# Target blocks ranked by their edges, and the front part of layer 1 made inside layer 0's loop over groups

### Which function is being tuned?

```python
def reference(x, src, dst, edge_type_8, L0_gnn_conv_weights, L0_gnn_attn_l, L0_gnn_attn_r, L0_gnn_h_bias, L1_gnn_basis, L1_gnn_comp, L1_gnn_loop_w, L1_gnn_h_bias, L1_gnn_ln_gamma, L1_gnn_ln_beta):
...
        feat_all = jnp.einsum('ni,rhid->rnhd', inputs, conv_weights)
        feat_src_e = feat_all[edge_type, edge_src]
        feat_dst_e = feat_all[edge_type, edge_dst]
        el = jnp.sum(feat_src_e * attn_l[edge_type], axis=-1)
        er = jnp.sum(feat_dst_e * attn_r[edge_type], axis=-1)
        e = jax.nn.leaky_relu(el + er, negative_slope=LEAKY_SLOPE)
        m = jax.ops.segment_max(e, edge_dst, num_segments=N_NODES)
        ex = jnp.exp(e - m[edge_dst])
        denom = jax.ops.segment_sum(ex, edge_dst, num_segments=N_NODES)
        alpha = ex / denom[edge_dst]
        h = jax.ops.segment_sum(alpha[..., None] * feat_src_e, edge_dst, num_segments=N_NODES)
        h = h.reshape(N_NODES, OUT_FEAT) + h_bias
        return h
...
        W = jnp.einsum('rb,bio->rio', comp, basis)
        h_all = jnp.einsum('ni,rio->nro', node_feats, W)
        msgs = h_all[src, edge_types]
        agg = jax.ops.segment_sum(msgs, dst, num_segments=node_feats.shape[0])
        rgcn_out = agg + node_feats @ loop_w + h_bias
        h = jax.nn.gelu(rgcn_out + node_feats, approximate=False)
        mu = jnp.mean(h, axis=-1, keepdims=True)
        var = jnp.mean(jnp.square(h - mu), axis=-1, keepdims=True)
        return (h - mu) * jax.lax.rsqrt(var + LN_EPS) * ln_gamma + ln_beta
    h = jnp.maximum(_layernorm(x, axis=-1), 0.0)
    x = x + _L0_gnn_ref(h, ..., src, dst, edge_type_8)
    h = jnp.maximum(_layernorm(x, axis=-1), 0.0)
    x = x + _L1_gnn_ref(h, src, dst, edge_type_8, ...)
    return x
```

### What does the change do?

The blocks 0 to 28 are ranked on the chip by their number of edges, the smallest first; block 29, the partial one, stays last. Chunks are laid out in that order, and block numbers for loads and stores are read from a table on the chip. With this order the block of rank r is complete when group r + 4 is done. In the loop over groups, VectorE then finishes that block (division, bias, skip, norm), ScalarE applies the norm, TensorE transposes it, and one iteration later TensorE makes its table rows in four quarters and its product with the loop weights together with the bias and the block itself, which go to ACC. These products take float32 operands as they are, 8 matmuls of 512 columns and some smaller ones for a block, in place of split ones. SyncE loads the block of x, stores the new block to a buffer in HBM and the four quarters to the table. Blocks of rank 27, 28 and 29 follow after the loop. Layer 1's loop no longer has the product with the loop weights, and the output is stored block by block.

```diff
--- before.py
+++ after.py
...
+    w1d = nc.dram_tensor("w1d", [128, 2, 2048], F32).ap()
+    xn = nc.dram_tensor("xn", [NB, 128, D], F32).ap()
+    tab1p = tab1.rearrange("(q r) f -> q (r f)", r=NREL)
...
+        W1 = over("w1", [128, 2, 2048], F32, x_at)
+        ST1 = over("st1", [128, 4, 512], F32, x_at + 16384)
+        XB = over("xb", [128, 2, D], F32, x_at + 24576)
+        HT = over("ht", [128, 2, 128], F32, x_at + 26624)
+        LWS = over("lws", [128, 2, D], F32, x_at + 27648)
+        HB0 = over("hb0s", [128, D], F32, x_at + 29696)
+        HB1 = over("hb1s", [1, D], F32, wex_at)
...
+        def finished_in(g):
+
+            return g - 4
...
+        def quarter_bank(j):
+
+            return PB[2 + j % 2]
+
+        def block_rows(e, engine, r, t):
+
+
+            if r == NB - 1:
+                return t[full:full + min(128, t.shape[0] - full)]
+            at = nc.values_load_multi_w_load_instructions(
+                nbi[0:1, r:r + 1], engines=[engine], min_val=0, max_val=(NB - 2) * 128, skip_runtime_bounds_check_because=
+                "the table of ranks holds the numbers of blocks 0 to NB - 2, times 128")[1]
+            return t[bass.ds(at[0], 128)]
...
+            def load_block(r):
+
+                if r > 1:
+                    sp.wait_ge(s_h, NB + r - 1)
+                    sp.wait_ge(d_xn[r % 2], 16 * (r // 2))
+                t = block_rows(sp, SYE, r, x)
+                sp.dma_start(XB[0:t.shape[0], r % 2, :], t).then_inc(d_xb[r % 2], 16)
+
+            def store_block(r):
+
+                sp.wait_ge(s_xn, r + 1)
+                sp.dma_start(xn[r], XB[:, r % 2, :]).then_inc(d_xn[r % 2], 16)
+
+            def store_table(r):
+
+                t = block_rows(sp, SYE, r, tab1p)
+                for j in range(4):
+                    sp.wait_ge(s_ev, moved(r, j))
+                    sp.dma_start(t[:, 512 * j:512 * j + 512], ST1[:, j, :]).then_inc(d_st[j], 16)
...
+                r = finished_in(g)
+                if 0 <= r and g < NG - 1:
+                    store_block(r)
+                    if r:
+                        store_table(r - 1)
+                    load_block(r + 2)
...
+            last = finished_in(NG - 1)
+            store_table(last - 1)
+            store_block(last)
+            load_block(last + 2)
+            store_block(last + 1)
+            store_table(last)
+            store_block(last + 2)
+            store_table(last + 1)
+            store_table(last + 2)
...
 
-            for b in range(4, NB - 1, 5):
-                sp.wait_ge(s_ap, so_far(b, True))
-                sp.wait_ge(s_pl, so_far(b, False))
-                sp.dma_start(out[(b - 4) * 128:(b + 1) * 128, :].rearrange("(b p) f -> p b f", p=128),
-                             X[:, b - 4:b + 1, :]).then_inc(d_out, 16)
-            sp.wait_ge(s_ap, so_far(NB - 1, True))
-            sp.wait_ge(s_pl, so_far(NB - 3, False))
-            sp.dma_start(out[25 * 128:28 * 128, :].rearrange("(b p) f -> p b f", p=128), X[:, 25:28, :]).then_inc(d_out, 16)
-            sp.wait_ge(s_pl, so_far(NB - 1, False))
-            sp.dma_start(out[28 * 128:full, :], X[:, NB - 2, :]).then_inc(d_out, 16)
-            sp.dma_start(out[full:N, :], X[0:TAIL, NB - 1, :]).then_inc(d_out, 16)
-            sp.wait_ge(d_out, 8 * 16)
+            for b in range(NB):
+                t = block_rows(sp, SYE, b, out)
+                if alone(b):
+                    sp.wait_ge(s_ap, so_far(b, True))
+                else:
+                    sp.wait_ge(s_pl, so_far(b, False))
+                sp.dma_start(t, X[0:t.shape[0], b, :]).then_inc(d_out, 16)
+            sp.wait_ge(d_out, NB * 16)
 
         @block.gpsimd
...
+
+                number = inc[:, 0:NB - 1].bitcast(I32)
+                dv.wait_ge(*o.last())
+                on(dv.tensor_tensor(bse[:, :], stt[:, 1:NB + 1], stt[:, 0:NB], ALU.subtract))
+                on(dv.scalar_tensor_tensor(inc[:, :], bse[:, :], 32.0, io30[:, :], ALU.mult, ALU.add))
+                on(dv.tensor_tensor(gt29, down(inc), over_ranks(inc), ALU.is_gt))
+                on(dv.tensor_reduce(nch[:, 0:NB - 1], gt29, AX, ALU.add))
+                on(dv.tensor_tensor(is29, over_ranks(nch), down(io30), ALU.is_equal))
+                on(dv.tensor_tensor(gt29, is29, over_ranks(inc), ALU.mult))
...
+            def finish(r):
+
+                s = r % 2
+                a = ACC[:, ROW0 * r:ROW0 * r + D].rearrange("p (h d) -> p h d", h=4)
+                sums = H0[:, 0, :]
+                dv.wait_ge(*o.last())
+                dv.tensor_scalar(dn4[:, s, :], ACC[:, ROW0 * r + D:ROW0 * (r + 1)], 1e-30, None, ALU.max).then_inc(*o.of())
+                dv.wait_ge(*o.last())
+                dv.reciprocal(rc4[:, s, :], dn4[:, s, :]).then_inc(*o.of())
+                dv.wait_ge(*o.last())
+                dv.tensor_tensor(sums.rearrange("p (h d) -> p h d", h=4), a,
+                                 rc4[:, s, :].unsqueeze(2).to_broadcast([128, 4, HD]), ALU.mult).then_inc(*o.of())
+                if r == 0:
+                    dv.wait_ge(d_hb, 16)
+                dv.wait_ge(*o.last())
+                dv.tensor_tensor(sums, sums, HB0[:, :], ALU.add).then_inc(*o.of())
+                dv.wait_ge(d_xb[s], 16 * (r // 2 + 1))
+                dv.wait_ge(*o.last())
+                dv.tensor_tensor(XB[:, s, :], XB[:, s, :], sums, ALU.add).then_inc(*o.of(s_xn))
+                dv.wait_ge(*o.last())
+                dv.bn_stats(st6[:, r, :], XB[:, s, :]).then_inc(*o.of())
+                dv.wait_ge(*o.last())
+                dv.bn_aggr(mv[:, r, :], st6[:, r, :]).then_inc(*o.of())
+                norm_scale(r, r + 1, FIN + r)
 
             lanes, shift, gamma = PB[5][:, 384:512], PB[0][:, 0:256], PB[5][:, 0:256]
             dv.wait_ge(*o.last())
@@ -1532,42 +1617,12 @@
                 if g + 1 < NG:
                     onehot0(g + 1, 0)
                     load_places(g + 1)
+                if finished_in(g) >= 0:
+                    finish(finished_in(g))
             for q in range(added_in_turn(NG - 1), GROUPS[NG - 1][1] // 2):
...
-            for b in range(NB):
-                first_columns(1, b)
-                if b + 1 < NB:
-                    remainder(1, b + 1)
-                if b + 2 < NB:
-                    finish(b + 2)
-                last_columns(1, b)
-
+            finish(NB - 2)
+            finish(NB - 1)
...
+            def move_quarter(r, j):
+
+                ac.wait_ge(s_mm, product_of(r, j))
+                if r:
+                    ac.wait_ge(d_st[j], 16 * r)
+                ac.activation(ST1[:, j, :], quarter_bank(j)[:, :], ACT.Copy).then_inc(*o.of(s_ev))
+
+            def move_own(r):
+
+                ac.wait_ge(s_mm, product_of(r, 4))
+                ac.activation(ACC[:, ROW0 * r:ROW0 * r + D], PB[2][:, 0:D], ACT.Copy).then_inc(*o.of(s_own))
+
+            def normed(r):
+
+                root(r, r + 1, FIN + r)
+                ac.wait_ge(s_nm, FIN + r)
+                if r:
+                    ac.wait_ge(s_tr, NB + r)
+                ac.activation(H0[:, 1, :], XB[:, r % 2, :], ACT.Relu, bias=nmr[:, r:r + 1], scale=rs[:, r:r + 1]).then_inc(*o.of(s_h))
+
+            def move_flipped(r):
+
+                ac.wait_ge(s_tr, NB + r + 1)
+                ac.activation(HT[:, :, :].rearrange("p c n -> p (c n)"), PB[3][:, 0:256], ACT.Copy).then_inc(*o.of(s_ht))
...
+                r = finished_in(g - 1)
+                if r > 0:
+                    move_quarter(r - 1, 0)
+                    move_quarter(r - 1, 1)
+                if r >= 0:
+                    normed(r)
+                if r > 0:
+                    move_quarter(r - 1, 2)
+                    move_quarter(r - 1, 3)
+                    move_own(r - 1)
+                if r >= 0:
+                    move_flipped(r)
...
+            def flip_block(r):
+
+                pe.wait_ge(s_h, NB + r + 1)
+                if r:
+                    pe.wait_ge(s_ev, moved(r - 1, 3))
+                if r == finished_in(NG - 1):
+                    pe.wait_ge(s_kt, KT + 2)
+                pe.transpose(PB[3][:, 0:128], H0[:, 1, 0:128], ident[:, :])
+                pe.transpose(PB[3][:, 128:256], H0[:, 1, 128:256], ident[:, :]).then_inc(s_tr, 1)
+
+            def block_products(r):
+
+
+                pe.wait_ge(s_ht, r + 1)
+                if r == 0:
+                    pe.wait_ge(d_wj, 3 * 16)
+                if r:
+                    pe.wait_ge(s_own, r)
+                for j in range(4):
+                    if j > 1:
+                        pe.wait_ge(s_ev, moved(r, j - 2))
+                    for c in range(2):
+                        last = pe.matmul(quarter_bank(j)[:, :], HT[:, c, :], W1[:, c, 512 * j:512 * j + 512], start=(c == 0), stop=(c == 1))
+                    last.then_inc(s_mm, 1)
+                pe.wait_ge(s_ev, moved(r, 2))
+                pe.matmul(PB[2][:, 0:D], ones[0:1, :], HB1[:, :], start=True, stop=False)
+                for c in range(2):
```

(138 more changed lines are left out.)

751 lines of the change are left out of this document (276 added, 475 removed).

### What did one profiled run look like?

How to read it: one execution, slowest core, us unless ns; L and a number is a source line. 1 busy time by engine, 2 the same in 40 slices (tenths; PEclk the granted TensorE clock), 3 DMA queues, 4 the chain that set the end, 5 groups by cost and what they waited for, 6 DMA issues and landing times.

```text
span 4127.7 us, 38487 instructions
## 1 busy us (share of the span) xinstructions
PE 1967.5 (48%) x8319; PEld 1496.0 (36%) x8319; DVE 1600.7 (39%) x3360; ACT 592.2 (14%) x1181; POOL 1998.9 (48%) x2113
## 2 busy tenths in 40 slices
PE   8845555555555555556972323333224232223334
PEld 7733333333343433334861322222223232222223
DVE  6645454555555555555761212122112212111224
ACT  4332222212221112220530000000000000000003
POOL 6645555555555555554026534444434444444441
PEclk9966666666666666667995656666566666566667
DMA  8453333333333333332453222222212222222221
GB/s 238 157 196 108 102 109 107 103 109 107 104 106 107 106 100 98 108 108 90 171 169 93 76 57 66 69 69 71 62 52 63 67 68 67 62 62 60 68 68 47
DMA packets 181004, 397.57 MB, mean 96 GB/s; under 512 B 52107, under 2 KB 104387, under 8 KB 172449
## 3 DMA queue, kind: packets, MB, share of 16 engines
q0 software_dynamic: 93152, 255.66, 22.6%
q1 hardware_dynamic: 83264, 137.20, 9.8%
q10 hardware_dynamic: 4352, 2.24, 0.2%
HBM read 320.39 MB, written 74.55 MB: 96 GB/s over the span
## 4 chain that ended last, share of the span: by engine, by line
SPq 29%; issue 25%; PE 22%; DVE 11%; another core or an unknown queue 9%; ACT 1%; DVEq 1%; DMA 0%; POOL 0%; ACTq 0%; POOLq 0%
SPq L531 25%; PE PB L1934 11%; PE PB L1877 7%; SPq L526 4%; DVE ZX L1387 4%; DVE ACC L1359 2%; DVE OHZ L1377 2%; PE PB L2002 1%; DVE ERM L1368 1%; PE PB L1986 1%; DVEq L1335 1%; PE PB L2037 0%; ACT OHZ L1729 0%; PE PB L2044 0%
## 5 line engine op out<-in xcount | busy, mean ns | idle before, releaser
L880 POOL DMA_INDIRECT ZX<-tab,KI x1918 | 1824.2, 951 | 1950.7 <-PE PB L1934 1010.2
L1934 PE MATMUL PB<-ZX,OHZ 128*128 128x260 f32 (+1 forms) x3850 | 1244.5, 472 | 969.8 <-issue 580.4
L1934 PEld LDWEIGHTS PB<-ZX,OHZ 128*128 128x128 f32 x3850 | 890.6, 239 | 1241.2 <-issue 712.8
L1359 DVE TENSOR_TENSOR ACC<-ACC,PB 128x260 f32 (+1 forms) x997 | 421.6, 423 | 2280.8 <-remote 1063.3
L1877 PE MATMUL PB<-wh,hx 128*128 128x512 f32 (+2 forms) x980 | 306.7, 385 | 16.7 <-DVE hx L981 16.5
L1813 ACT ACTIVATE hxl<-ERM 128x256 fp32r<-128x256 f32 x30 | 12.5, 416 | 1911.7 <-DVE ERM L1594 1029.9
L1387 DVE TENSOR_TENSOR ZX<-ZX,PB 128x2048 f32<-128x2048 f32 (+1 forms) x125 | 284.1, 2273 | 0.0
L1877 PEld LDWEIGHTS PB<-wh,hx 128*128 128x128 f32 x980 | 189.1, 193 | 39.0 <-ACT hx L1684 17.0
L1986 PE MATMUL PB<-OHZ,ERG 128*32 128x256 bf16 x1494 | 115.8, 341 | 159.9 <-issue 149.2
L1934 PE MATMUL PB<-qs,OHZ 128*128 128x256 f32 x42 | 23.8, 671 | 352.8 <-DMA qs<-tab 276.4
L2002 PE MATMUL PB<-pick,ERM 128*128 128x16 f32 (+1 forms) x504 | 113.3, 375 | 155.1 <-DVE ERM L1368 150.8
(11 more groups left out here) (336 smaller groups left out, 1697.0 us busy)
## 6 DMA issues: line engine op xcount, KB each, us to landing
qs<-tab SPq DMA_DIRECT2D x2688, 1.0 KB
tab<-ZX SPq DMA_DIRECT2D x34, 1024.0 KB
qa<-tab ACTq DMA_DIRECT2D x2176, 1.0 KB
OHZ<-dlt SPq DMA_DIRECT2D x31, 1024.0 KB
ZX<-tab,KI POOLq DMA_INDIRECT x1918
tab<-ZX SPq DMA_DIRECT2D x24, 1040.0 KB
ZX<-tab SPq DMA_DIRECT2D x896, 1.0 KB
TD<-typ SPq DMA_DIRECT2D x31, 256.0 KB
```

The source lines that it names most:

```text
L880: pool.indirect_dma_start(to, None, tab, at).then_inc(d_fe[g % 2][part(g, k) * layer], 16)
L1359: dv.tensor_tensor(a, a, bank(done + i)[:, 0:width], ALU.add).wait_op(*previous, "sem-ge").then_inc(*o.of(s_add))
L1934: last = pe.matmul(p, OH[:, slot, k + i, :], rows_, start=(i == 0), stop=(i == n - 1))
```

### How long did it take before?

| what | value |
|---|---|
| median of 3 runs | 4129.25 us (4125.95 to 4133.52) |
| profiled execution, its own time | 4129.52 us |
| span of the profile | 4127.7 us |
| busy share PE / PEld / DVE / ACT / POOL | 48% / 36% / 39% / 14% / 48% |
| mean granted clock of TensorE | 0.676 |

### What was expected?

Layer 0's loop was taken as one chain through TensorE, VectorE and ScalarE, layer 1's as following the issue of row loads. 4129 - 190 + 257 + 45 + 12 = 4253 us, 8 times in 10 between 4090 and 4350 us.

### Faster or slower?

The edit cost 3.1% of the run time.

The changed kernel takes 4260.66 us (median of 8 runs, 4245.87 to 4266.86), the kernel before 4129.54 us beside it (8 runs). The ratio is 1.0313, 95% interval 1.0295 to 1.0331: it is 3.1% slower. The forecast was 4253 us. The profiled executions span 4267.1 and 4127.7 us, 139.4 us apart.

What follows compares the result with a forecast made beforehand.

Steps and rivals of the forecast that it cites:

- The price of an iteration: Layer 0's loop: a block's products and two transposes add 11 us, 1.5 us of it in TensorE's idle gap, so 9.5 us.
- The finish running beside: Layer 0's loop: VectorE's finish of a block, 3.3 us, runs beside TensorE's products and is not added to the sum.
- What the columns cost: TensorE in layer 0's loop: 16 records of 512 columns a block, priced from 260-column records at 0.385 us, later 0.24 us.
- Behind the loop: After layer 0's loop: separate table stage removed, 190 us saved; three blocks at about 12 us plus some 10 us setup, 45 us.
- the thirty stores: Output stores: thirty in place of eight, each with a block number read into registers, cost 12 us.
- Layer 1 left as it is: Layer 1's loop follows the issue of row loads, so its time stays unchanged although its small products go away.
- the 27 blocks in layer 0's loop: Layer 0's loop: 27 iterations carry a block at 9.5 us each, about 257 us added.
- The strongest other side: Layer 0's loop: VectorE's 19.27 us idle stretch absorbs the work, leaving 4.5 us an iteration; about 4106 us; faster 0.27.

### Why was the prediction right, and where it was not?

**The main cause.** The change puts a block's products between two steps of the chain that sets layer 0's loop. An iteration went from 53.9 to 61.6 us. From the scores of the first group to those of the last, 26 iterations carry a block: 26 x 7.7 = 200 us, and 199.9 us were measured; the stretch behind the loop, without the stage that made the table, shrank by only 128.7 us. These two are 71 of the 139 us by which the profiled executions differ; 52 came in layer 1's loop, 12 at the start and 4 at the end. The place in the iteration is exact: from the end of the selection to the transpose of the next scores 2.17 us became 11.60, a gain of 9.43 us, and no other part of the iteration grew. With the products left in whole and the finish on VectorE and the norm's square root left out, the iteration still took 61.4 us; with the finish alone and no products it took 56.4 us. So TensorE's queue, holding the quarters (a block's table rows in four parts) and the own product (the block times the loop weights) ahead of a transpose that the whole chain waits for, is the cause: with the finish left out the scores were ready 9.9 us before the transpose began, and TensorE took the products first. The finish on VectorE is nearly hidden behind it.

**The price of an iteration.** The forecast put 11 us of products and transposes ahead of the chain's transpose, less 1.5 us of idle time: 9.5 us at that spot. Measured were 9.43 us, with 11.60 us from the selection to the transpose and an old gap of 2.17 us on average, where 1.5 us had been read from one iteration; the two differences cancel. What it did not count is that a busy TensorE holds its clock: the granted clock between the transpose and the last exponential on ScalarE was 1.00 in the changed kernel and 0.75 on average before, and that stretch fell from 9.05 to 7.74 us. With the products cut to 32 columns a record the clock there was 0.77 and the stretch 8.80 us. The higher clock thus gave back 1.3 us of each iteration; the rest of the iteration gave another 0.4. Hence 7.7 us an iteration where 9.5 had been forecast.

**The finish running beside.** Right: alone it costs 2.6 us an iteration (56.4 against 53.9 us), together with the products 0.2 us (61.6 against 61.4), which is no more than two traces of the same loop differ by. In the changed kernel VectorE waits 5.12 us for the square root, which looks like the culprit in a view of the waits. Taking the square root ahead cut this wait to 0.27 us and the time stayed (ratio to the kernel before 1.0299, interval 1.0251 to 1.0348; of the change itself 1.0313).

**What the columns cost.** The forecast priced records by their columns. That holds for the sum, but it isn't what could be saved: with 32 columns in place of 512 the 16 records still took 3.8 us, the hand-offs to ScalarE and back came to light, and the clock stayed low (0.50 up to the transpose). The iteration took 61.7 us, as long as with all columns. Only with the finish gone as well did it fall, to 59.3 us. What makes up the remaining 5.4 us over the kernel before was not measured apart; the trace shows about 30 records for a block, waits for the moves, and the own product at half clock.

**Behind the loop.** Forecast were 190 us saved and 45 us left. The 190 us ended at 2147 us, but SyncE's first row load of layer 1 starts at 2138.1 us in that trace; from the end of layer 0's sums to it were 182.8 us, and in the changed kernel 40.8. So this part saved 142 us of the 145 forecast. The three last blocks took 10.0 us each, not 12; the first row load came 10.6 us behind the quarters of the last of them, about 6 us of it for issuing the loads that bring the blocks back from HBM. Between the last group's scores and the end of the sums the changed kernel took 13.3 us more: 9.0 us are the products of the 27th block, which the forecast had counted in the loop, and most of the rest are those of the 26th, which still hold up the last transpose. That is how 142 became the 128.7 us measured from the last scores on. From the last row load to the end, where the thirty stores lie, it took 4.4 us more, not 12; the stores were not measured apart.

**Layer 1 left as it is.** This step failed. The forecast took layer 1's loop as unchanged because SyncE's row loads set it. They do, but their rate is not fixed: the 2688 loads took 1969.0 us in place of 1916.9. The runs put this down to the work that was taken out of this loop. In the kernel before, with the own products left out of layer 1 and ScalarE's row loads unpaced, the same loads took 1970.9 us and the kernel 4183.9 us beside 4140.2; so neither the new order of blocks nor the new buffers are needed for it. Pacing ScalarE's loads in the changed kernel as before left them at 1961.6 us and the kernel at 4260.0 us, so the pace is at most 7 of the 52 us. No run left the own products out of the kernel before with the pace kept. Counted in the traces over the middle 19 of the 21 chunks that SyncE loads: a load that was issued within 1.3 us of the start of a GpSimd gather was followed by the next after 1.10 us before, 1.21 us without the own products and 1.22 us in the changed kernel; any other after 0.43 to 0.44 us, in all three. What makes a gather cost SyncE more when this work is gone stays open; no run isolates it. Each of these stretches comes from one profiled execution.

**The start.** 11.7 us more before the first group, with the ranking of the blocks ahead of it, were not forecast. They are only seen, not isolated.

**The number.** 4253 us was forecast and 4261 measured, and that they lie so close is luck, by errors that cancel: the 27 blocks in layer 0's loop were put at 257 us and cost 213 (199.9 and 13.3), 44 us too dear; layer 1's 52 us and the start's 12 us were left out; the stage behind the loop was 3 us too favourable, the stores 8 us too dear. These add up to +15 us against the span's growth of 139.4 us, where 124 were forecast.

**The strongest other side.** The forecast named a stretch of each iteration, 19 us of idle time on VectorE while TensorE issues slowly, and asked whether it would absorb the new work. It did not: from the first to the last matmul of the next group's scores 26.4 us became 26.0, and VectorE's idle time of that kind went from 1063.3 to 1071.6 us. The stretch kept its length wherever the chain put it, so what is put ahead of it is added in full.

### What carries over to other kernels?

Before work is moved into "free" time of an engine, look at where in the iteration that time lies: an in-order queue that is half idle still holds back the chain if the work stands ahead of the one instruction that others wait for. Here a block cost 7.7 us in the loop, and the old stage, with TensorE busy all the time at a granted clock of 1.00 (2000 to 2100 us), took 183 us for 30 blocks, 6.1 us each. When cutting one suspected cost leaves the time as it is, cut its neighbour alone and then both: two chains that run side by side hide each other's price.

### What did the runs show of the hardware?

- TensorE's clock pays part of added work back. Behind a stretch with TensorE busy for 12.3 of 12.6 us the granted clock was 1.00 and twelve records of 260 columns took 2.79 us; in the kernel before, where it had idled 1.54 us before the transpose, they took 4.62 us at 0.61.
- A matmul record in float32 did not get shorter below 32 columns: at a granted clock of 0.50, 8 records of 32 columns took 1.9 us, 0.24 us each, and 4 of 16 columns 1.0 us, 0.25 us each. Records of 512 columns began every 0.85 us at that level.
- A table load on ScalarE took 1.28 us. The Trainium skill, page "ScalarE: Activation LUTs", section "What ACT_TABLE_LOAD costs", gives about 1283 ns for the load and another 1380 ns of draining. The first agrees with 1.28 us; of the second the trace shows nothing, and here the measurement decides: the load began at 1013.06 us, 0.02 us behind the end of a move, and the square root behind it at 1014.35. The iteration's second load, ahead of the exponential, lay in ScalarE's idle time (1019.03 us, the next operation at 1022.79), and so did the first when the finish ran alone.
- SyncE's direct row loads were issued 1.10 to 1.22 us apart within 1.3 us of the start of a GpSimd gather and 0.43 to 0.44 us apart otherwise. Their 1 KB packets took no longer in the changed kernel (63.1 ns on average, 64.2 before), though the loads took 2.7% longer in all. In the kernel before, leaving out the own products, with ScalarE's loads unpaced, was enough for that (1970.9 us in place of 1916.9).

```profile
1013.06 1.28 ACT L1701 ACT_TABLE_LOAD   x1
1014.35 0.20 ACT L1701 ACTIVATE sd<-ve 128x1 f32<-128x1 f32 x1
```

These two rows are ScalarE's timeline in the changed kernel, in the iteration shown above.
